# Two table gathers in flight, waited for by a semaphore per half of the samples

**Trace summary.** One profiled execution on the slowest core, in us unless ns is written; L12 is line 12 of the kernel. 1 busy time (PEld: TensorE's weight loads), 2 busy tenths in 40 slices (PEclk: granted clock), 3 DMA queues, 4 the chain that ended last, 5 costly groups with the idle time before them and its releaser, 6 DMA issues.

```text
span 556.7 us, 9667 instructions; the slowest of 8 cores (548.3 to 556.7 us)
## 1 busy us (share of the span) xinstructions
PE 401.2 (72%) x3721; PEld 130.5 (23%) x3721; DVE 315.5 (57%) x309; ACT 252.2 (45%) x257; POOL 218.5 (39%) x166
## 2 busy tenths in 40 slices
PE   0003251556274799999999899999999979999800
PEld 0001010111021222222222232223236635344200
DVE  0003030515063576667665365999988876777696
ACT  0101221242334366575664464787765535555612
POOL 4323333323233888888888357884000000000000
PEclk9999757595778788888888788999999989999965
DMA  1000010000000000100111001000000000000000
GB/s 17 10 12 10 10 18 10 11 12 8 13 11 10 18 18 19 21 18 19 22 19 24 14 16 20 14 17 11 1 2 4 4 2 4 1 1 1 1 1 0
DMA packets 6411, 6.13 MB, mean 11 GB/s; under 512 B 3676, under 2 KB 3808, under 8 KB 6368
## 3 DMA queue, kind: packets, MB, share of 16 engines
q0 software_dynamic: 5120, 5.34, 5.2%
q1 hardware_dynamic: 1248, 0.19, 0.2%
HBM read 5.51 MB, written 0.00 MB: 10 GB/s over the span
## 4 chain that ended last, share of the span: by engine, by line
PE 57%; DMA 25%; issue 9%; DVE 6%; another core or an unknown queue 1%; ACT 1%; POOL 1%; POOLq 0%; DVEq 0%; ACTq 0%
PE ps L323 32%; PE ps L338 16%; DMA raw<-lin_last,idx 13%; DMA raw<-lin_first,idx 12%; PE ps L309 4%; PE ps L295 2%; PE ps L275 1%; PE ps L285 1%; DVE dot L553 1%; ACT hid L407 1%; DVE summed L555 1%; DVE mx L538 1%; DVE total L546 1%; POOL raw L257 1%
## 5 line engine op out<-in xcount | busy, mean ns | idle before, releaser
L445 DVE TENSOR_TENSOR prod<-et 128x2048 f32<-128x2048 f32 x90 | 203.7, 2288 | 188.8 <-ACT et L372 148.4
L407 ACT ACTIVATE hid<-ps,b_col 128x1024 f32<-128x1024 f32 x206 | 221.8, 1117 | 146.7 <-PE ps L323 137.1
L323 PE MATMUL ps<-prod,w 64*64 64x512 f32 x1648 | 227.3, 671 | 10.8 <-DVE prod L445 7.4
L257 POOL DMA_INDIRECT raw<-lin_first,idx x80 | 118.3, 1479 | 89.7 <-DMA raw<-lin_last,idx 59.5
L257 POOL DMA_INDIRECT raw<-lin_last,idx x80 | 99.4, 1243 | 73.4 <-DMA raw<-lin_first,idx 55.6
L338 PE MATMUL ps<-hid,w_slot 128*32 128x512 f32 x824 | 127.2, 674 | 0.7 <-ACT hid L407 0.4
L323 PEld LDWEIGHTS ps<-prod,w 64*64 64x64 f32 x1648 | 57.9, 144 | 177.9 <-issue 176.8
L275 PE MATMUL ps<-ident,raw 128*128 128x128 f32 x80 | 16.9, 348 | 113.3 <-DMA raw<-lin_last,idx 113.3
L372 ACT COPY et<-ps 128x512 f32<-128x512 f32 x20 | 11.7, 583 | 93.5 <-PE ps L275 89.2
L275 PEld LDWEIGHTS ps<-ident,raw 128*128 128x128 f32 x80 | 10.9, 172 | 130.2 <-issue 130.2
L338 PEld LDWEIGHTS ps<-hid,w_slot 128*32 128x32 f32 x824 | 17.3, 112 | 65.8 <-issue 63.5
(11 more groups left out here) (36 smaller groups left out, 122.7 us busy)
## 6 DMA issues: line engine op xcount, KB each, us to landing
raw<-lin_first,idx POOLq DMA_INDIRECT x80, 2.4
raw<-lin_last,idx POOLq DMA_INDIRECT x80, 2.4
idx<-x_idx SPq DMA_DIRECT2D x2, 40.0 KB, 1.8
sorter<-sorting SPq DMA_DIRECT2D x1, 64.0 KB
w<-W SPq DMA_DIRECT2D x1, 32.0 KB
b_col<-b SPq DMA_DIRECT2D x2, 0.5 KB
w_col<-W SPq DMA_DIRECT2D x1, 0.5 KB
wf_col<-Wf SPq DMA_DIRECT2D x1, 0.5 KB
```

Of the source, the lines that this page charges most:

```text
L257: nc.gpsimd.indirect_dma_start(out=raw[:, g, r // HALVES, ROW * (r % HALVES):ROW * (r % HALVES + 1)], out_offset=None, in_=(lin_first, lin ...
L323: mm = nc.tensor.matmul(ps[K * xy:K * (xy + 1), 2 * (u % ZRING) + h, :], w1[half, :], prod[half, (g * NS + k) % RING, q, :], start=True, s ...
L407: nc.scalar.activation(hid[:, u % HRING, :], z, ACT.Relu, bias=b1_col[:, 0:1]).then_inc(hid_ready, 1)
L445: ins = nc.vector.tensor_tensor(to.rearrange("p q (i x) -> p q i x", i=FPC), one.unsqueeze(1).to_broadcast([P, CHUNKS, FPC, P]), other.uns ...
```

**Timings so far.**

| | us |
|---|---|
| median of 3 runs | 558.53 (558.14 to 558.67) |
| the profiled execution | 558.29 |
| its span (slowest core, core 1) | 556.7 |
| outside the span | 1.6 |
| spans of the 8 cores | 548.3 to 556.7 |
| PE busy on core 1 | 401.2 (72%) |
| DVE, ACT, POOL busy on core 1 | 315.5, 252.2, 218.5 |

**Computes.**

```
linear_part = sum(lin_table[x], axis=1)
embd = V_table[x]                                    # 4096 x 40 x 64
pw = embd[:, :, None, :] * embd[:, None, :, :]       # products of each pair of fields
h = relu(einsum('bijk,ka->bija', pw, W1) + b1)
scores = einsum('bija,ao->bijo', h, W2) + b2
probs = softmax(scores, axis=2)
weighted_embd = sum(sum(probs * pw, axis=2), axis=1)
y = sigmoid(linear_part + weighted_embd @ Wf + bf)
```

**Change tried.** It does three things. Gather r of a group now waits for gather r-2 of the group to land (`IN_FLIGHT = 2`), for all r from 2 to 79 of both groups. To make that exact, the semaphore of a block becomes two, one for each half, and whoever waited for the block's 128 counts waits for 64 of each. And `ASKED_AT` is gone: POOL no longer waits for TensorE.

```diff
-SINGLY = (4, 56)
+IN_FLIGHT = 2
...
-        rows_there = [[sem(f"rows{g}_{m}") for m in range(BLOCKS)] for g in range(G)]
+        rows_there = [[[sem(f"rows{g}_{m}_{h}") for h in range(HALVES)] for m in range(BLOCKS)] for g in range(G)]
...
-        HALF = FPC * HALVES // 2
-        ASKED_AT = {(0, HALF * e): at for e, at in zip(range(8, 2 * BLOCKS), (1, 3, 4, 6, 8, 10, 12, 14, 17, 19, 22, 24))}
-        ASKED_AT |= {(1, HALF * e): 26 + 2 * e for e in range(2 * BLOCKS)}
...
-            sp.wait_ge(rows_there[0][2], 16 * FPC * HALVES)
+            for h in range(HALVES):
+                sp.wait_ge(rows_there[0][2][h], 16 * FPC)
...
-                    if g == 0 and SINGLY[0] <= r < SINGLY[1]:
-
-                        pool.wait_ge(rows_there[g][(r - 1) // (FPC * HALVES)], 16 * ((r - 1) % (FPC * HALVES) + 1))
-                    if (g, r) in ASKED_AT:
-
-                        pool.wait_ge(z_done, units_before(ASKED_AT[g, r]))
+                    if r >= IN_FLIGHT:
+
+                        e = r - IN_FLIGHT
+                        pool.wait_ge(rows_there[g][e // (FPC * HALVES)][e % HALVES], 16 * (e // HALVES % FPC + 1))
...
-                            rows_there[g][r // (FPC * HALVES)], 16)
+                            rows_there[g][r // (FPC * HALVES)][r % HALVES], 16)
...
-                pe.wait_ge(rows_there[g][m], 16 * FPC * HALVES)
+                for h in range(HALVES):
+                    pe.wait_ge(rows_there[g][m][h], 16 * FPC)
...
-                    dve.wait_ge(rows_there[g][m], 16 * FPC * HALVES)
+                    for h in range(HALVES):
+                        dve.wait_ge(rows_there[g][m][h], 16 * FPC)
```

**Outcome.** Run time went down by 12.6%.

The changed kernel takes 488.96 us (median of three, 486.83 to 500.03) against 558.53 before: a ratio of 0.8737, 95% interval 0.869 to 0.8783, 12.6% faster. In the 500.03 execution, a slow one, two cores of one die had a lower granted clock (0.862) than the others, and the ratio leaves it out. The forecast was 478, in a range of 456 to 515.

A forecast was written before the change was run, and what follows sets the result against it. Gathers one after another were taken to bound the kernel up to about 184 us, dense TensorE from there. Last turn 327 + 149.2 behind it + 1.6 outside the span = 478 us, range 456 to 515.

The forecast's parts named there:

- Latency lies beside latency: Gathers up to group 0's block 6: two in flight overlap, so a pair takes 3.16 us in place of 6.32.
- The second stage: From group 0's block 6 to the last turn: TensorE-paced, 217.6 us as before; last turn taken at 327.
- the first stage: Start to the turn of group 0's block 6, where gathers decide: that turn moves from 184.1 to 106, 78 us earlier.
- the 3 us that I put over the TensorE-paced value for gathers: Last turn in group 1: taken at 327, 3 over the TensorE-paced 323.6, because gathers must keep up.
- the second in flight takes little from this: Dense TensorE stretches: pairs keep nearly the earlier 1.80 to 2.00 us a gather; 104 gathers take 187 to 208 us.
- Gathers of group 1 come late: Rival, second stage: 2.2 us a gather in place of 2.0 for 104, 486 us; about 500 at 2.4; chance 0.10.
- The tail: After the last turn (last steps, dots, softmax): 149.2 us, untouched by the change.
- the added waits: Two semaphores in place of one and POOL's wait at nearly every gather: taken as 0, 6 us kept for the range.
- the price of 1.45 a gather: Estimate from bursts on cores 3 and 0: each gather takes 1.45 us of something all engines' releases pass through.
- no more than two can be waiting: Reason, beside 1.58 a gather in pairs, why stalls vanish and the slowest core becomes like core 0: 6.5 us less.
- the rival in which the releases are late all the time: Rival: pairs saturate the shared queue from the start, every hop between engines late; about 640 us; chance 0.05.
- The rival of a clock that stays at 0.81: Rival: TensorE's stretches from 354 on grow by 23%, 20 to 40 us, giving 498 to 518; chance 0.09.

The follow-up runs named there:

- the half and the cut products: Changed kernel (pairs) with each DVE cross product written for half its columns, output not the reference's: 448.03 us; with whole products cut into two instructions: 465.79 us.

**Why the prediction was right, and where it was not.**

**Latency lies beside latency.** Right: 3.12 a pair for 3.16 forecast, while DVE is idle. Block 1 was turned at 30.1 (30), block 2 at 45.7 (43), block 3 at 61.5 (58), block 6 at 110.0 (106). Most of the miss of 4 is DVE's hold on POOL, for which I added too little at blocks 2 and 3: 15.6 and 15.8 us a block where I had 13 and 15.

**The second stage.** The sum put the last turn at 327, and it came at 337.06. Of the 10 us, 4 come from the first stage and 6 from here, but the way there was another. I let TensorE pace it with the mixture of clocks of before (217.6 us from block 6 to the last turn). TensorE was faster: 101.3 us to group 1's block 1, at a granted clock of 1.00. On core 0 before the same way took 121.0, from 183.34 to this turn:

```profile
304.35 0.75 PE L275 MATMUL ps<-ident,raw 128*128 128x128 f32 x4
```

The rest of the stage took 96.6 then, with no turn waiting, and takes 125.7 now. The gathers took back what the clock gave: 2.35 each in the dense stretch, where I had 1.80 to 2.00, and (337.06 - 237.45) / 6 = 16.6 us a block in the last six, where I had 15.6. So the step that failed is the 3 us that I put over the TensorE-paced value for gathers, and behind it their pace: "the second in flight takes little from this" was wrong by its own figures. I had 4.2 us for two of the pairs where free ones took 3.46, and went on with the free pace. With the ratio it would have been 2.00 x 4.2 / 3.46 = 2.43 each at full clock, and 2.35 was measured. The rival *Gathers of group 1 come late* is what happened: it put 2.2 each and 486 us, and from 110.04 to the last turn the 104 gathers took (337.06 - 110.04) / 104 = 2.18 each. That the total lies only 11 over the forecast is in part luck: TensorE won 121.0 - 101.3 = 19.7 us against my sum, and the late gathers cost 125.7 - 96.6 = 29.1. DVE's hold in pairs is behind this, as the half and the cut products show.

**The tail.** 487.4 - 337.06 = 150.3 for 149.2. I put the added waits at 0, and nothing in the turns or the tail shows a cost; no run takes them out by themselves.

**The stall, and why it vanished.** That it would vanish was right, and the price of 1.45 a gather, from two bursts of different length, came out as 1.457 on two cores and 1.40 on two others of a die. Wrong is the reason beside it, that "no more than two can be waiting": three in flight, also a bound, stalled one die from the start. Two in flight go without a late release because a pair takes 3.12, so 1.56 a gather, over 1.457. I also didn't see that it is a matter of the die, though only cores of one die were stalled long in the trace before. And the rival in which the releases are late all the time was no idle one: it did not come at 1.56, but at 1.21 it did, with 621 us for the 640 worked out.

**The asking.** That it had held the stall in bounds was not in the prediction, which only saw that it held POOL back. With the gathers singly and without it the kernel took 604. That nothing but landings need hold POOL in pairs was right: 489.60 with the asking, 488.96 without.

**The clock.** The rival of a clock that stays at 0.81 didn't come: the slowest core was granted 1.00 from 110 to 211 while TensorE was busy 99.58 of 101 us (core 1 before had 0.81). All eight cores were granted 0.98 to 1.00 there. By the rule of the Trainium skill (TensorE: Matmul & The Clock Gate, Part 1, "Seeing it yourself") a die with three cores in dense matmuls goes to 13/16 and stays there for as long as the load lasts; this stretch doesn't agree with it.

**What to carry to other kernels.**

When many small software-issued gathers run, work out their pace in each stretch, not only their latency: two in flight nearly halve the time of a chain that is bound by their latency, but gathers like these, kept closer than some 1.46 us apart, stopped all engines of cores on one die, and the cores of the other die gave no sign of it. So look at every core, and leave a margin: 1.44 held in one kernel and failed in the next, 1.52 held. Where POOL stands behind DVE, cut DVE's long instructions: a gather waits for the end of one, not for their sum.

**What the runs showed of the hardware that was not expected.**

On one die of a chip other engines' releases come late as if a 128-row gather took 1.457 us (two cores) or 1.40 us (the two others) of a queue that they pass through; with gathers 1.21 apart ACT got an instruction each 23 us on core 5. On the other die of the same chip 19 gathers in a row 1.21 apart did no harm (445 to 452 us). On two of the chips of the experiments the stalls were on cores 4 to 7, and on the third the kernel before was slower there; in the trace before, cores 2 and 3 stalled longest. What the queue is, why one die has it, whether the cores of the die share it and whether its price depends on rows or bytes of a gather was not tried. POOL's gather that starts within a DVE product of two SBUF inputs ends about 0.83 behind it, as the earlier trace rows had it, and halving the instruction, not the work, brought 23 us. The Trainium skill (SBUF — State Buffer, "SBUF: two separate sides") says that a DVE instruction with two SBUF inputs, if it starts first, keeps the shared ports for its whole length against a GpSimd instruction that reads SBUF. The trace agrees on the hold to the instruction's end; which access of the gather is held it doesn't show.
